# Token block 3 of twelve states folded by ScalarE and GpSimd in a Mamba-and-router kernel

## The edit

Folds of token block t = 3 for states 0 to 11 are done by ScalarE: state 0 into a buffer `part`, states 1 to 11 each into one of two buffers `staged`, and GpSimd adds `staged` to `part` (11 additions of 128 x 512). VectorE starts block 3 anew at state 12 with a plain multiply into `acc_last` and goes on to state 15; one GpSimd addition then merges `part` into it. The other blocks stay with VectorE. The turns and folds of state 15 are done in steps 0 to 3 of the next iteration, so `acc` is doubled and its turning back moves to steps 7 to 13. The addition of z x Dp is split: ScalarE scales z into `yT`, VectorE adds the PSUM bank. TensorE's products are issued in pieces of one matmul (two for the out and down products) at steps of their own, and most numbers in `STEPS` move. `ones_b` is set by a memset and no longer loaded.

```diff
--- before.py
+++ after.py
...
-    pe_xT=(0, 2), pe_gate_in=(3, 6, 8, 10, 13, 14, 16, 17), pe_bc=(20, 22), pe_dt=(24, 25, 27, 28, 30, 31, 35, 36), pe_bcT=39,
-    pe_out=(20, 21, 23, 24), pe_x1T=(31, 35), pe_gate_up=(37, 39, 43, 45, 47, 48, 50, 51, 52, 54, 56, 58), pe_down=(6, 9, 10, 12, 14, 16, 18, 19),
-    pe_xlT=(34, 38), pe_logits=43, pe_counts=53, act_ss=21, act_xn=41, act_hT=(1, 3), act_gate=(4, 9, 13, 15), act_bc=24, act_dt=(26, 29, 32, 37),
-    act_e=(30, 40), act_rounded=(33, 41), act_ln=45, act_c_tok=42, act_p_ss=27, act_x1n=29, act_hnT=(33, 36), act_ffn_gate=(38, 44, 46, 51, 54, 56),
-    act_row=25, act_xlT=(33, 38), act_probs=49, act_base=50, dve_z=(5, 9, 13, 16), dve_x1=(21, 24), dve_gate=(38, 44, 47, 50, 53, 57),
-    dve_gate_up=(39, 45, 48, 51, 54, 58), dve_row=(12, 19), dve_r_stats=20, dve_r_aggr=20, dve_logits=45,
-    dve_choice=50, dve_slot=58, pool_lost=(39, 44), pool_sum=(51, 56), pool_dt=(56, 57), pool_u=(56, 63), pool_x1x=42, pool_scatter=63,
-    pool_a_rsqrt=24, pool_p_rsqrt=28, pool_r_rsqrt=25, pool_b_rsqrt=50, act_first_fold=5, act_save=3,
+    pe_xT=(0, 7), pe_gate_in=(9, 9, 10, 12, 13, 13, 14, 15, 16, 16, 18, 19, 20, 20, 20, 20), pe_bc=(21, 21, 21, 22),
+    pe_dt=(24, 24, 25, 25, 28, 28, 28, 28, 31, 31, 31, 31, 34, 34, 35, 36), pe_bcT=44, pe_out=(15, 19, 20, 20, 21, 21, 24, 24), pe_x1T=(30, 33),
+    pe_gate_up=(37, 37, 40, 40, 42, 43, 44, 44, 46, 46, 48, 48, 49, 49, 52, 52, 53, 53, 54, 54, 55, 55, 60, 63),
+    pe_down=(0, 0, 1, 1, 2, 4, 4, 4, 4, 5, 5, 5), pe_xlT=(33, 37), pe_logits=47, pe_counts=53, act_ss=25, act_xn=61, act_hT=(3, 8),
+    act_gate=(11, 15, 18, 23), act_bc=24, act_dt=(27, 30, 32, 37), act_e=(35, 39), act_rounded=(38, 43), act_ln=47, act_c_tok=46, act_p_ss=26,
+    act_x1n=29, act_hnT=(34, 35), act_ffn_gate=(37, 44, 47, 51, 55, 58), act_row=31, act_xlT=(33, 38), act_probs=50, act_base=63,
+    dve_z=(10, 14, 19, 20), dve_x1=(22, 23), dve_gate=(37, 44, 47, 50, 53, 61), dve_gate_up=(38, 45, 49, 52, 54, 63), dve_row=(3, 7), dve_r_stats=7,
+    dve_r_aggr=13, dve_logits=46, dve_choice=51, dve_slot=59, pool_lost=(45, 48), pool_sum=(52, 59), pool_dt=(57, 59), pool_u=(58, 60), pool_x1x=47,
+    pool_scatter=63, pool_a_rsqrt=36, pool_p_rsqrt=33, pool_r_rsqrt=32, pool_b_rsqrt=48, act_first_fold=6, act_save=2, pe_acc=(7, 10, 11, 13),
+    dve_yT=(8, 9, 12, 13), act_zdp=(0, 2, 5, 6), act_fold=9, pool_merge=7, pool_add=14,
...
-            acc = sb("acc", [P, NT, DI])
+            acc_ring = [sb(f"acc{i}", [P, NT - 1, DI]) for i in range(2)]
+            acc_last = sb("acc_last", [P, DI])
+
+            def acc(par, t):
+
+                return acc_ring[par][:, t, :] if t < NT - 1 else acc_last[:, :]
+
+            part = sb("part", [P, DI])
+            staged = [sb(f"staged{i}", [P, DI]) for i in range(2)]
...
+            def due(key, k):
+
+                return [j for j, step in enumerate(at[key]) if step == k]
...
+            LAST = 11
+            T_ACT = NT - 1
+            ON_ACT = [(0, t) for t in range(NT)] + [(n, T_ACT) for n in range(1, LAST + 1)]
+            ON_DVE = [(n, t) for n in range(NS) for t in range(NT) if (n, t) not in ON_ACT]
+            ADDS = LAST
+
+            def folds_by_act(i, n, t):
+
+                return i * len(ON_ACT) + (ON_ACT.index((n, t)) + 1)
+
+            def folds_by_dve(i, n, t):
+
+                return i * len(ON_DVE) + (ON_DVE.index((n, t)) + 1)
...
+                def add(i, n):
+
+                    pool.wait_ge(s["act_folded"], folds_by_act(i, n, T_ACT))
+                    if n > 1:
+                        pool.wait_ge(s["part_added"], i * ADDS + (n - 1))
+                    pool.tensor_tensor(part[:, :], part[:, :], staged[n % 2][:, :], ALU.add).then_inc(s["part_added"], 1)
+
+                def merge(i):
+
+                    pool.wait_ge(s["part_added"], i * ADDS + ADDS)
+                    pool.wait_ge(s["dve_folded"], folds_by_dve(i, NS - 1, T_ACT))
+                    pool.tensor_tensor(acc_last[:, :], acc_last[:, :], part[:, :], ALU.add).then_inc(s["merged"], 1)
+
                 def side(i, par, n):
+                    if on("scan", i):
+                        if n >= at["pool_add"] + 4 and (n - at["pool_add"]) % 4 == 0 and (n - at["pool_add"]) // 4 <= LAST:
+                            add(i, (n - at["pool_add"]) // 4)
+                    if on("feed", i) and n == at["pool_merge"]:
+                        merge(i - 1)
...
-                                first_fold(i, par, k - at["act_first_fold"])
+                                fold(i, par, 0, k - at["act_first_fold"])
+                            if k > at["act_fold"] and (k - at["act_fold"]) % DB == 0 and (k - at["act_fold"]) // DB <= LAST:
+                                fold(i, par, (k - at["act_fold"]) // DB, T_ACT)
...
-                            feed(i, k)
+                            if k == at["act_save"]:
+                                save(i - 1, NS - 1)
+                            feed(i, par, k)
...
-                def first_fold(i, par, t):
-                    if t == 0:
+                def fold(i, par, n, t):
+                    if n == 0 and t == 0:
                         if first(i, 0):
                             act.wait_ge(s["head_c"], 1)
                         if some(v := before(A_RING, i)):
                             act.wait_ge(s["a_free"], v)
-                    act.wait_ge(s["ht_ready"], 64 * i + (t + 1))
-                    act.activation(acc[:, t, :], hB[t % 2][:, :], ACT.Copy, scale=c_tok[par][:, t, 0:1]).then_inc(s["stt_done"], 1)
+                    if n == 0 and t == T_ACT and some(v := i):
+                        act.wait_ge(s["merged"], v)
+                    if n > 2:
+                        act.wait_ge(s["part_added"], i * ADDS + (n - 2))
+                    to = acc(par, t) if t != T_ACT else part[:, :] if n == 0 else staged[n % 2][:, :]
+                    act.wait_ge(s["ht_ready"], 64 * i + 4 * n + t + 1)
+                    act.activation(to, hB[t % 2][:, :], ACT.Copy, scale=c_tok[par][:, t, n:n + 1]).then_inc(s["act_folded"], 1)
...
+                    if k in at["act_zdp"]:
+                        d = at["act_zdp"].index(k)
+                        if d == 0 and on("project", i - 1):
+                            act.wait_ge(s["dt_ready"], 2 * i + 2)
+                        act.activation(yT[:, d, :], z[1 - par][:, d, :], ACT.Copy, scale=dp_s[:, d:d + 1]).then_inc(s["z_scaled"], 1)
...
-                    def fold(n, t):
-
+                    def fold(i, par, n, t):
+                        if (n, t) in ON_ACT:
+                            return
                         dve.wait_ge(s["ht_ready"], 64 * i + 4 * n + t + 1)
-
-                        dve.wait_ge(s["stt_done"], 64 * i + (4 if n == 1 else 4 * (n - 1) + t + 1))
-                        dve.scalar_tensor_tensor(out=acc[:, t, :], in0=hB[t % 2][:, :], scalar=c_tok[par][:, t, n:n + 1], in1=acc[:, t, :],
-                                                 op0=ALU.mult, op1=ALU.add).then_inc(s["stt_done"], 1)
+                        if t == T_ACT and n == LAST + 1:
+                            dve.tensor_scalar(acc(par, t), hB[t % 2][:, :], c_tok[par][:, t, n:n + 1], None, ALU.mult).then_inc(s["dve_folded"], 1)
+                            return
+                        if n == 1:
+                            dve.wait_ge(s["act_folded"], folds_by_act(i, 0, t))
+                        else:
+                            dve.wait_ge(s["dve_folded"], folds_by_dve(i, n - 1, t))
+                        dve.scalar_tensor_tensor(out=acc(par, t), in0=hB[t % 2][:, :], scalar=c_tok[par][:, t, n:n + 1], in1=acc(par, t),
+                                                 op0=ALU.mult, op1=ALU.add).then_inc(s["dve_folded"], 1)
...
-                                fold(n - 1, db)
+                                fold(i, par, n - 1, db)
+                        if on("feed", i) and k < DB:
+                            fold(i - 1, 1 - par, NS - 1, k)
...
-                            fold(NS - 1, t)
...
+                    if k in at["dve_yT"]:
+                        d = at["dve_yT"].index(k)
+                        dve.wait_ge(s["z_scaled"], 4 * c + d + 1)
+                        dve.wait_ge(p_ready[d % 2], p_count(d % 2, i, f"acc{d}"))
+                        dve.tensor_tensor(yT[:, d, :], pB[d % 2][:, :], yT[:, d, :], ALU.add).then_inc(p_free[d % 2], 1)
...
-                    def turn(n, t):
+                    def turn(i, n, t):
 
                         if t == 0:
                             pe.wait_ge(s["scan_done"], 64 * i + 4 * n + 4)
-                        if some(v := 64 * i + 4 * n + t - 1):
-                            pe.wait_ge(s["stt_done"], v)
+                        if n > 0 or t > 1:
+                            left = (n, t - 2) if t > 1 else (n - 1, t + 2)
+                            if left in ON_ACT:
+                                pe.wait_ge(s["act_folded"], folds_by_act(i, *left))
```

(82 more changed lines are left out.)

34 lines of the change are left out of this document (12 added, 22 removed).

## The computation

```python
# x: (4, 2048, 256), D = 256, D_INNER = 512, D_STATE = 16, FFN hidden 704, 8 experts of width 1024
h = rmsnorm(x, norm1_w)
z = (h @ in_proj_w.T) * sigmoid(h @ gate_proj_w.T)
dt = softplus(z @ dt_w.T + dt_b)
Bm, Cm = split(z @ x_proj_w.T)
dA = exp(dt[..., None] * A)                     # A = -exp(A_log), 16 states
dBz = (dt * z)[..., None] * Bm[:, :, None, :]
h = scan over tokens: h[t] = dA[t] * h[t-1] + dBz[t]
y = einsum('bldn,bln->bld', h, Cm) + z * Dp     # the sum over 16 states
x1 = x + y @ out_proj_w.T
hn = rmsnorm(x1, ffn_norm_w)
x2 = x1 + (silu(hn @ ffn_gate_w.T) * (hn @ ffn_up_w.T)) @ ffn_down_w.T
x = layernorm(x + x2)
# then top-1 routing over 8 experts with capacity, relu FFN of the chosen expert, layernorm(x + .)
```

## Where the time went without the edit

| | |
|---|---|
| time, 3 runs | 2882.66 us median (2882.28 to 2890.74) |
| profiled execution | 2877.0 us, span 2875.2 us, mean granted TensorE clock 0.902 |
| busy over the span | PE 82%, PEld 54%, DVE 84%, ACT 53%, POOL 65% |
| 2250 to 2350 us, last scans | DVE busy 94.43 of 100 us |
| 2450 to 2875 us, expert part | PE busy 380.05, DVE 242.86 of 425 us |

### Profiler output for the unedited kernel

One profiled execution on the slowest core, in us unless ns is written; L12 is line 12 of the kernel. 1 busy time (PEld: TensorE's weight loads), 2 busy tenths in 40 slices (PEclk: granted clock), 3 DMA queues, 4 the chain that ended last, 5 costly groups with the idle time before them and its releaser, 6 DMA issues. The chain is left out here.

```text
span 2875.2 us, 38758 instructions
## 1 busy us (share of the span) xinstructions
PE 2365.2 (82%) x10912; PEld 1560.2 (54%) x10912; DVE 2420.4 (84%) x3330; ACT 1525.9 (53%) x2780; POOL 1862.5 (65%) x1527
## 2 busy tenths in 40 slices
PE   5768897979797979797979797979796777699997
PEld 2445454545454545454545454545454544588886
DVE  2999989899999999999999999999999972466564
ACT  4556464646464656464646464656564522555453
POOL 1796778686868696869686868696969632123232
PEclk8969898989898989898989898989898888899998
DMA  7110101010101010101010111111101010323220
GB/s 239 40 52 30 44 23 66 23 68 23 67 23 68 23 66 24 60 31 59 31 58 33 52 38 42 49 39 51 52 31 52 23 52 15 105 76 106 75 76 30
DMA packets 84910, 152.12 MB, mean 53 GB/s; under 512 B 8876, under 2 KB 60402, under 8 KB 84672
## 3 DMA queue, kind: packets, MB, share of 16 engines
q1 hardware_dynamic: 78528, 132.83, 14.0%
q0 software_dynamic: 6144, 16.56, 1.6%
HBM read 115.38 MB, written 34.34 MB: 52 GB/s over the span
## 5 line engine op out<-in xcount | busy, mean ns | idle before, releaser
L357 POOL TENSOR_TENSOR ub<-u,b_all 128x512 f32<-128x512 f32 x1024 | 1278.8, 1278 | 238.7 <-DVE h L717 206.3
L717 DVE TENSOR_TENSOR_SCAN h<-dA,carry,ub 128x512 f32<-128x512 f32 x1024 | 1302.4, 1274 | 48.9 <-ACT dA L501 25.9
L501 ACT ACTIVATE dA<-dt,A 128x512 f32<-128x512 f32 x1024 | 693.7, 687 | 533.2 <-DVE h L717 514.2
L838 PE MATMUL hB<-cst,h 128*128 128x128 f32 x4096 | 693.7, 306 | 326.8 <-DVE h L717 222.4
L838 PEld LDWEIGHTS hB<-cst,h 128*128 128x128 f32 x4096 | 518.4, 155 | 675.3 <-issue 352.6
L694 DVE SCALAR_TENSOR_TENSOR acc<-hB,c_tok,acc 128x512 f32<-128x512 f32 x960 | 698.9, 728 | 68.3 <-PE hB L838 65.1
L844 PE MATMUL aB<-z,w_dt_s 128*128 128x512 f32 x480 | 230.3, 602 | 23.5 <-ACT u L575 14.6
L1269 POOL DMA_INDIRECT out<-y,rows x64 | 73.2, 1144 | 263.6 <-DVE y L1233 249.0
L844 PE MATMUL pB<-hnT,w_fg_s 128*128 128x512 f32 (+1 forms) x384 | 209.1, 672 | 27.3 <-DVE gu L758 26.6
L844 PE MATMUL pB<-w_fd_s,gu 128*128 128x256 f32 (+1 forms) x768 | 199.9, 391 | 0.1
L844 PE MATMUL pB<-hnT,w_fu_s 128*128 128x512 f32 (+1 forms) x384 | 191.5, 623 | 0.0
(11 more groups left out here) (183 smaller groups left out, 3485.9 us busy)
## 6 DMA issues: line engine op xcount, KB each, us to landing
b_all<-b_scratch SPq DMA_DIRECT2D x128, 512.0 KB, 3.8
b_all<-in_w SPq DMA_DIRECT2D x16, 1024.0 KB, 7.3
slots_dram<-row SPq DMA_DIRECT2D x16, 520.0 KB, 7.3
rows<-slots_dram SPq DMA_DIRECT2D x16, 520.0 KB, 3.7
xa<-in_x SPq DMA_DIRECT2D x16, 512.0 KB, 3.8
xp<-in_x SPq DMA_DIRECT2D x16, 512.0 KB, 6.8
out<-xlT SPq DMA_DIRECT2D x16, 512.0 KB, 3.2
w_dt_s<-in_w_dt SPq DMA_DIRECT2D x1, 1024.0 KB, 6.9
```

The lines of the kernel that those rows point to most:

```text
L357: pool.tensor_tensor(ub[n % 2][:, d, :], u[par][:, d, :], b_all[:, n % 8, :], ALU.mult).then_inc(s["ub_ready"], 1)
L501: act.activation(dA[dA_bank(k)][:, :], dt[par][:, db, :], ACT.Exp, scale=A[:, db, n:n + 1]).then_inc(s["da_ready"], 1)
L717: dve.tensor_tensor_scan(h[n % 2][:, db, :], dA[dA_bank(k)][:, :], ub[n % 2][:, db, :], carry[:, k:k + 1], ALU.mult, ALU.add).then_inc(s[" ...
L838: last = pe.matmul(to[:, k * rows:(k + 1) * rows], tile, ident[0:rows, 0:rows], start=True, stop=True, is_transpose=True)
```

## On the chip

About level: a run takes 0.39% less time than it did.

The changed kernel takes 2872.95 us in the median of 20 runs (2849.79 to 2880.85), beside 2882.47 us for the kernel before: ratio 0.9961, 95% interval 0.9949 to 0.9973. That is 9.5 us faster, where 2780 us had been forecast, 102 us faster. The profiled execution took 2870.84 us, span 2868.8 us.

A forecast was written before the change was run, and what follows sets the result against it. VectorE was taken to set the pace in the scan stretch: 7.0 plus 1 us saved, less 1.5 us of waits, is 6.5 us x 16 = 104 us off 2882.7, 2779; predicted 2780 us, 8 times in 10 between 2745 and 2830.

The forecast's parts named there:

- What leaves VectorE: Scan stretch: 11 folds of block 3 leave VectorE per iteration, at 0.64 us each, saving 7.0 us.
- The idle time at the chunk's boundary: Iteration boundary: moving the last state's turn and fold into the next iteration hides idle time, 1 us by estimate.
- Load of the other engines: Per iteration, ScalarE gains 10.2 us of folds and scalings; GpSimd gains 15.3 us of additions and a merge.
- New waits take back 1.5 us: New waits for ub, dA and hB, above all late in the iteration, return 1.5 us of the 8.0 us saved.
- GpSimd as a threat: Late in each iteration GpSimd falls behind while ScalarE delays dA, returning 9 us: 2899 us; chance of slower 0.04.
- TensorE as nearly full: Scan stretch: TensorE, busy 122 us of a 145.7 us iteration, is nearly as full as VectorE.
- The worth of a fold: Scan stretch: each fold costs VectorE 0.64 us, not its record's 728 ns, and is counted on the path.
- Head and expert part stay: Outside the 16 iterations: the head and expert part keep their time, so no gain or loss there.

## Afterwards

### Why the prediction was wrong, and what it had right

The main cause: the moved folds freed VectorE of 7.6 us a chunk, and 6.0 us of it came back as new waits of VectorE (6.7 us by the sums in the table below). They have two sources. One is GpSimd's eleven additions a chunk: shortened to 32 of 512 columns, the kernel took 2808.71 us, ratio 0.9779, against 0.9961 for the change, 52 us less. The other is a wait of 4.08 + 2.47 = 6.55 us a chunk at steps 20 and 21 (0.6 us before), where the last gate product, its tanh, the last input product and then the turn stand one behind the other. Shortening those last two products alone, to 64 of 512 tokens, left the wait at 6.7 us and the time at 2866.46 us, as tanh then waited in ScalarE's queue and the out product behind took 2.83 us instead of 1.89 at a granted clock of 0.50. With these two and the four B/C products behind them shortened and the tanh moved a step ahead as well, the kernel took 2744.98 us, ratio 0.9547, another 67 us less. Mean us for a chunk, summed from the traces over chunks 2 to 13 (steps 0 to 37 in which TensorE was busy in brackets):

| kernel | a chunk | VectorE idle | at steps 20, 21 | at step 0 | steps 0 to 37 | steps 38 to 63 |
|---|---|---|---|---|---|---|
| before | 145.3 | 10.0 | 0.6 | 1.2 | 80.3 (76.6) | 65.0 |
| changed | 144.5 | 16.7 | 6.55 | 3.2 | 84.8 (76.1) | 59.7 |
| additions short | 141.0 | 13.3 | 6.55 | 1.2 | 83.8 (76.6) | 57.2 |
| additions and chain short | 136.8 | 9.2 | 2.3 | 1.3 | 79.7 (72.0) | 57.1 |

With both shortened, VectorE idles no more than before the change, and the whole relief shows; both kernels leave out part of the work, so their times tell what the waits cost and are no goal. The two sources add up to more than 6.0 us because the change also took waits away, 4.3 us of them at steps 16, 43 and 63. Where the relief was lost is plain too: in steps 38 to 63 VectorE's busy time fell by 5.9 us and the time by 5.3 us; in steps 0 to 37 its busy time fell by 1.8 us and the time grew by 4.5 us. (The last state's four folds moved from the one stretch to the other.)

- **What leaves VectorE: right.** 11 folds at 0.64 us, 7.0 us a chunk in the forecast; 121.9 us of busy time over 16 chunks, 7.6 us, in the profile.
- **The idle time at the chunk's boundary, 1 us to be gained: wrong in the net.** The 1.2 us at step 63 went, but the wait for the next chunk's first scan grew from 1.2 to 3.2 us.
- **Load of the other engines: right in size.** GpSimd was forecast to gain 15.3 us a chunk and gained 14.5; ScalarE 10.2 and 9.2 (1525.9 to 1673.5 us over 16 chunks).
- **"New waits take back 1.5 us": the step that failed.** They took 6.0 us. The engines that would cause them were named; the size was wrong. I took VectorE's high busy share for the sign that it alone sets the pace. Freed time was thus counted in full at all steps, with a small allowance that came from no row. The table in the diff puts both last products into TensorE's step 20, their tanh at ScalarE's step 23 and the two gatings at VectorE's steps 19 and 20, with one PSUM bank between all of them. In the timeline of the kernel before, the 4 records of two such 128x512 matmuls take about 1.9 us and a turn 0.6 us, so the two products, tanh and turn are 1.9 + 0.6 + 1.9 + 0.6 = 5.0 us and two waits between, against one scan of 1.2 us that VectorE has left to do: some 4 us of wait could have been estimated before the run.
- **GpSimd as a threat: right engine, wrong weight and place.** It was named with a wait of 9 us in the worst case and a part of 1.5 us in the likely one, late in the iteration. The wait stands at the chunk's start: in each of chunks 3 to 13 the first scan began 0.29 us after its `ub` had ended, where the kernel before had it ready 5.5 to 8.6 us ahead. The additions account for 52 us.
- **TensorE as nearly full: in part, and open.** Taking 3.2 us a chunk off it in steps 0 to 37 by a shorter last dt product, where no long wait stood, gave 2849.95 us, 0.4% below the change, about a quarter of those 3.2 us. Cutting the chain gave 2.1 to 2.3%, but it took 4.7 us of TensorE's work with it. TensorE was busy 95% of steps 0 to 37 in the kernel before (76.6 of 80.3 us) and did the same work after, so as long as that work stays there, this stretch had at most some 4 us to give. In steps 38 to 63 TensorE was busy 44.8 of 65.0 us; no run moved work there. Two tables with all the work done that placed the last input product behind the turn gave 0.9972 and 1.0166: in each the wait at steps 20 and 21 fell to 3.35 us, and others rose elsewhere, by as much or more. Whether a table exists that does all the work without such a wait stays open, and so does how much of the 6.55 us is due to the order of the products and how much to their amount.
- **The worth of a fold.** Nine folds put back on VectorE, and so nine additions off GpSimd, cost 18 us (ratio 1.0024), not the 92 us of 9 x 0.64 x 16. That is the net of two effects. Beside the kernel with the eleven additions shortened it is 73 us, which also holds two full additions a chunk: with GpSimd relieved, up to four fifths of a fold's length counts. Time freed on VectorE was thus worth something, and the additions that it was paid with took part of it back.
- **"Head and expert part stay": not told apart from spread.** In the two profiles the last scan ended 12.4 us sooner, and what follows took 6.0 us longer (528.4 and 522.4 us); over the shortened variants this part took 521 to 530 us.

The Trainium skill, Perfetto Trace Analysis, § Identifying the Most-Contended Engine, takes the engine with the highest occupancy as the one to relieve first. The trace agrees that this was VectorE (135.56 of 150 us), but 121.9 us taken off it gave 9.5 us; here the measurement decides. The same page, § Optimization Strategy, says that the most-contended engine can change over time and to trace each gap to what ends it. This trace agrees: in the kernel before TensorE is busy for 76.6 us and VectorE for 74.8 of the 80.3 us of steps 0 to 37, but 44.8 and 60.6 of the 65.0 us after them, and the two gaps have two different enders.

### What to carry to other kernels

Before you count freed time of the busiest engine as gain, lay the new step table of the other in-order engines beside it, and add up the longest chain through a shared single buffer that now stands ahead of what the freed engine needs next. Move work to a third engine only with a look at where in the loop that engine already lags: here a busy share of 74% in a middle stretch (111.17 of 150 us) hid that GpSimd had each chunk's first operand ready only 5.5 to 8.6 us ahead. When an experiment shortens a chain's links, look in the trace whether the wait itself went, before you judge what the wait costs. And when an edit relieves one engine and loads another, as putting the folds back did, its time is a net of both; a second run that holds one of them still is needed to read it.

### What the runs showed of the hardware

- With the last gate and input products cut to 64 tokens, TensorE was busy 1.56 of 4 us, and then the granted clock was 0.50, its lower level of 1.2 GHz, for 3 us, and 0.60 in the mean of the next 4 us; the eight out-product records took 2.83 us instead of 1.89 at the upper level of 2.4 GHz. Less work on TensorE gave no time back there. The Trainium skill, TensorE: Matmul & The Clock Gate, § What's actually happening, says that the gate follows how busy the array has been; the trace agrees.
- VectorE and GpSimd ran side by side with no operation becoming longer: with GpSimd busy 130.87 of 150 us instead of 111.17, the scan took 1273 ns (1274 before) and GpSimd's multiply 1276 ns (1278). The Trainium skill, SBUF — State Buffer, § SBUF: two separate sides, says that these two engines exclude each other when, among others, a VectorE operation has two SBUF inputs and GpSimd's reads SBUF; scan and fold here have one large operand in PSUM, and the trace agrees in that neither grew.
